# Dense matrix products split up and set apart, with a new order of tasks and of PSUM banks

## What was changed

The attention output becomes four tasks, each of half the sum over heads for one half of the rows, and the state space output two, one for each half of the rows. Both still write the same bank as before, and signal after the last part. The parts are placed among other tasks. The order of tasks changes on all four computing engines, and so does the table of bank places. The tasks s3 and o of chunk 2 move from the end of a step to the start of the next. The three products of the second feed-forward (keys, receptance, values) stood in a row behind transposes; receptance now comes first, the transposes for block n-1 stand ahead of keys, and a1(3) between keys and values. No product, element operation or transfer is added or dropped. The matmul part of the diff:

```diff
 PLACES_OF = [
-    [(0, ("qkv", 0)), (0, ("qkv", 8)), (0, ("gbc", 3)), (0, ("mask", 3)), (1, ("bc", 2)), (0, ("A1", 0)), (1, "wo"),
-     (2, ("ing", 0)), (0, ("Hs0", 1)), (2, ("y", 1)), (0, ("S2", 2)), (0, ("A1", 3)), (0, ("S2", 3))],
...
+    [(1, ("S3", 3)), (0, ("qkv", 6)), (1, "ms"), (0, ("gbc", 1)), (0, ("mask", 1)), (0, ("S1", 1)), (2, ("in", 2)),
+     (0, ("O", 0)), (0, ("O", 1)), (2, ("r", 4))],
...
 
-            def attention_out(n):
-
-                if n == 0:
-                    pe.wait_ge(*late_ready.at(0, 2))
-                for g in range(4):
-                    pe.wait_ge(*drained(("bc", g), n))
-                pe.wait_ge(*fill("wo", n))
-                for j in range(NJ):
-                    for i in range(NT):
-                        mm = pe.matmul(psum("wo")[:, j * D:(j + 1) * D], oT[:, i, j * P:(j + 1) * P], w_o[:, i, :],
-                                       start=i == 0, stop=i == NT - 1)
-                mm.then_inc(full_sem("wo"), 1)
+            def attention_out(part, n):
+
+                if part == 0:
+                    if n == 0:
+                        pe.wait_ge(*late_ready.at(0, 2))
+                    for g in range(4):
+                        pe.wait_ge(*drained(("bc", g), n))
+                    pe.wait_ge(*fill("wo", n))
+                j = part // 2
+                for i in range(part % 2 * NT // 2, (part % 2 + 1) * NT // 2):
+                    mm = pe.matmul(psum("wo")[:, j * D:(j + 1) * D], oT[:, i, j * P:(j + 1) * P], w_o[:, i, :],
+                                   start=i == 0, stop=i == NT - 1)
+                if part == 2 * NJ - 1:
+                    mm.then_inc(full_sem("wo"), 1)
 
             def ffn_receptance(L, m):
 
@@ -650,133 +654,154 @@
                     mm = pe.matmul(psum(use)[:, e * BT:(e + 1) * BT], w_c[:, 2 * v + e, :], h3[:], start=True, stop=True)
                 mm.then_inc(full_sem(use), 1)
 
-            def ssm_out(m):
-
-                pe.wait_ge(*gated3.at(m, 2))
-                pe.wait_ge(*fill("out", m))
-                for j in range(NJ):
-                    for e in range(NE):
-                        mm = pe.matmul(psum("out")[:, j * D:(j + 1) * D], yT[:, e, j * P:(j + 1) * P], w_out[:, e, :],
-                                       start=e == 0, stop=e == NE - 1)
-                mm.then_inc(full_sem("out"), 1)
+            def ssm_out(j, m):
+
+                if j == 0:
+                    pe.wait_ge(*gated3.at(m, 2))
+                    pe.wait_ge(*fill("out", m))
+                for e in range(NE):
+                    mm = pe.matmul(psum("out")[:, j * D:(j + 1) * D], yT[:, e, j * P:(j + 1) * P], w_out[:, e, :],
+                                   start=e == 0, stop=e == NE - 1)
+                if j == NJ - 1:
+                    mm.then_inc(full_sem("out"), 1)
 
             def step(n):
                 newest, one_back, two_back = at_work(n)
                 m, l = n - 1, n - 2
+                if one_back:
+                    s3(2, m)
+                    a2(3, m)
                 if newest:
                     transposes("xt1", n, xn1, 1)
                 if one_back:
-                    a2(3, m)
+                    o(2, m)
                 if newest:
                     gates(n)
+                if one_back:
+                    s3(3, m)
+                if newest:
                     qkv(0, n)
                     qkv(1, n)
                     qkv(2, n)
                     qkv(3, n)
-                if one_back:
-                    s3(3, m)
-                if newest:
                     qkv(4, n)
+                if one_back:
+                    o(3, m)
+                if newest:
                     qkv(5, n)
-                if one_back:
-                    o(3, m)
-                if newest:
-                    turn("kt", keys, 1, n)
                     qkv(6, n)
                     qkv(7, n)
-                if two_back:
-                    ffn_keys(2, l)
-                if one_back:
-                    head_means(m)
-                if newest:
+                    turn("kt", keys, 1, n)
                     qkv(8, n)
                     qkv(9, n)
+                if two_back:
+                    ffn_keys(2, l)
+                if newest:
+                    qkv(11, n)
                     qkv(10, n)
+                if one_back:
+                    head_means(m)
+                    new_state(3, m)
+                if two_back:
+                    ffn_receptance(2, l)
+                if newest:
                     decay_columns(n)
                     spread("gbc", g2, 1, n)
+                if two_back:
+                    ffn_values(2, l)
+                if newest:
                     spread("gbc", g2, 0, n)
-                    qkv(11, n)
+                if one_back:
+                    spread("bc", sc2, 3, m)
+                if newest:
                     spread("gbc", g2, 3, n)
+                if one_back:
+                    spread("bc", sc2, 0, m)
+                    spread("bc", sc2, 2, m)
+                if newest:
+                    spread("gbc", g2, 2, n)
+                    s1(0, n)
+                    add_mask(0, n)
+                if one_back:
+                    spread("bc", sc2, 1, m)
+                if newest:
                     add_mask(1, n)
-                    spread("gbc", g2, 2, n)
-                if two_back:
-                    ffn_receptance(2, l)
-                    ffn_values(2, l)
-                if newest:
+                    add_mask(2, n)
+                    turn("vt", values, 2, n)
                     add_mask(3, n)
-                    add_mask(2, n)
-                    add_mask(0, n)
-                    turn("vt", values, 2, n)
-                if one_back:
-                    new_state(3, m)
-                    spread("bc", sc2, 0, m)
-                if newest:
-                    s1(0, n)
-                if one_back:
-                    spread("bc", sc2, 2, m)
+                if one_back:
+                    attention_out(0, m)
                 if newest:
                     s1(1, n)
-                if one_back:
-                    spread("bc", sc2, 1, m)
-                    spread("bc", sc2, 3, m)
+                if two_back:
+                    transposes(("xt", 3), l, xn, 3)
                 if newest:
                     s1(2, n)
+                if one_back:
+                    attention_out(1, m)
+                if newest:
                     a1(0, n)
+                if two_back:
+                    ssm_in(0, l)
+                    ssm_in(1, l)
+                if one_back:
+                    attention_out(2, m)
+                if two_back:
+                    ssm_in(2, l)
+                if newest:
+                    s2(0, n)
+                if two_back:
+                    ssm_in(3, l)
+                if newest:
                     new_state(0, n)
-                    s2(0, n)
-                if one_back:
-                    attention_out(m)
-                if two_back:
-                    transposes(("xt", 3), l, xn, 3)
-                if newest:
                     a2(0, n)
+                if one_back:
+                    attention_out(3, m)
+                if two_back:
+                    ssm_gate_in(0, l)
+                    ssm_b(l)
+                if newest:
                     a1(1, n)
                     s3(0, n)
                 if two_back:
-                    ssm_in(0, l)
+                    ssm_c(0, l)
+                    ssm_c(1, l)
                 if newest:
                     s2(1, n)
                 if two_back:
-                    ssm_in(1, l)
-                    ssm_in(3, l)
-                    ssm_in(2, l)
-                    ssm_gate_in(0, l)
                     ssm_gate_in(1, l)
                 if newest:
                     o(0, n)
                     a2(1, n)
                 if two_back:
-                    ssm_b(l)
+                    ssm_out(0, l)
                 if newest:
                     new_state(1, n)
                 if two_back:
-                    ssm_c(0, l)
-                    ssm_c(1, l)
+                    ssm_out(1, l)
                 if newest:
                     s3(1, n)
                     a1(2, n)
                     o(1, n)
-                if two_back:
-                    ssm_out(l)
-                if newest:
+                    new_state(2, n)
                     s2(2, n)
-                    new_state(2, n)
+                if two_back:
+                    transposes(("xt", 4), l, xn, 4)
+                if newest:
                     s1(3, n)
                     a2(2, n)
                 if two_back:
-                    transposes(("xt", 4), l, xn, 4)
+                    ffn_receptance(4, l)
+                if one_back:
+                    transposes(("xt", 2), m, xn, 2)
+                if two_back:
+                    ffn_keys(4, l)
                 if newest:
```

(124 more changed lines are left out.)

141 lines of the change are left out of this document (55 added, 86 removed), and 8 rows, old and new, of the table PLACES_OF.

## The program it belongs to

```python
x = x + attention(layernorm(x), ...)     # 16 query heads, 4 key heads of 64, gated recurrence
x = x + ffn(layernorm(x), ...)           # r * (relu(k)^2 @ W_v)
x = x + state_space(layernorm(x), ...)   # W_in, convolution, scan, gate, W_out, layernorm
x = x + ffn(layernorm(x), ...)

# attention, one time step of one head
d = jnp.exp(gt)[..., None, None]
Hkk = d * Hkk + kt[..., :, None] * kt[..., None, :]
Hkv = d * Hkv + kt[..., :, None] * vt[..., None, :]
xq = qt
for _ in range(2):
    xq = qt - 0.25 * jnp.einsum('bhk,bhkl->bhl', xq, Hkk)
ot = jnp.einsum('bhk,bhkv->bhv', xq, Hkv)
# end of attention, and of the state space layer
return o.reshape(Bx, Tx, HQ * HV) @ Wo
y = jnp.einsum('btc,dc->btd', y, W_out)
```

## Where the time went without the edit

| | before |
|---|---|
| median time, 3 runs | 947.71 us (946.75 to 947.98) |
| profiled execution: its own time | 948.64 us |
| profiled execution: span of the slowest core | 946.6 us (cores 932.7 to 946.6) |
| mean granted TensorE clock, cores 0 to 7 | 0.854, 0.848, 0.850, 0.852, 0.870, 0.871, 0.863, 0.864 |
| TensorE (PE) busy | 842.0 us, 89% of the span |
| weight loads (PEld) busy | 657.6 us, 69% |
| VectorE (DVE) busy | 523.4 us, 55% |
| ScalarE (ACT) busy | 398.4 us, 42% |
| GpSimd (POOL) busy | 390.9 us, 41% |

### Its profile

How to read it: one execution, slowest core, us unless ns; L and a number is a source line. 1 busy time by engine, 2 the same in 40 slices (tenths; PEclk the granted TensorE clock), 3 DMA queues, 4 the chain that set the end, 5 groups by cost and what they waited for, 6 DMA issues and landing times. The chain is left out here.

```text
span 946.6 us, 18534 instructions; the slowest of 8 cores (932.7 to 946.6 us)
## 1 busy us (share of the span) xinstructions
PE 842.0 (89%) x7256; PEld 657.6 (69%) x7256; DVE 523.4 (55%) x1194; ACT 398.4 (42%) x733; POOL 390.9 (41%) x403
## 2 busy tenths in 40 slices
PE   4799999999899999999899998999899999884564
PEld 3667677777686867868686866878687776663453
DVE  4756875855576454755576544856476454333132
ACT  5715704923374304833375314833357133232211
POOL 2284386265334353156433354254452553112211
PEclk9599899999988887899887888889987887777775
DMA  8100000000000000000000000000000000000000
GB/s 236 57 1 2 1 12 2 2 12 1 12 2 1 12 1 13 1 12 1 13 1 1 13 1 12 2 1 13 1 13 1 1 1 1 13 0 1 11 1 11
DMA packets 9109, 11.76 MB, mean 12 GB/s; under 512 B 2192, under 2 KB 7056, under 8 KB 8896
## 3 DMA queue, kind: packets, MB, share of 16 engines
q1 hardware_dynamic: 9024, 10.58, 3.7%
HBM read 8.48 MB, written 2.10 MB: 11 GB/s over the span
## 5 line engine op out<-in xcount | busy, mean ns | idle before, releaser
L1139 DVE SCALAR_TENSOR_TENSOR y<-bank,w_conv,y 128x256 f32<-128x256 f32 x288 | 117.3, 477 | 13.7 <-ACT y L861 12.9
L491 PE MATMUL bank<-Pb,kv 64*64 64x256 f32 x768 | 114.3, 422 | 5.4 <-issue 2.9
L810 ACT ACTIVATE xn<-xres,ln_nb,ln_rs 128x256 f32<-128x256 f32 x48 | 26.3, 598 | 195.3 <-POOL ln_nb L1504 195.3
L1544 POOL TENSOR_TENSOR qE<-qT,expG 128x512 f32<-128x512 f32 x32 | 41.4, 1293 | 111.8 <-ACT qT L881 98.7
L1231 DVE SCALAR_TENSOR_TENSOR x<-bank,qT 128x512 f32<-128x512 f32 x64 | 43.6, 690 | 72.3 <-PE bank L496 68.3
L491 PEld LDWEIGHTS bank<-Pb,kv 64*64 64x64 f32 x768 | 51.6, 143 | 43.0 <-issue 23.9
L1222 DVE TENSOR_TENSOR Pb<-bank,M 128x512 f32<-128x512 f32 x96 | 63.7, 683 | 23.9 <-PE bank L479 20.9
L1589 POOL TENSOR_TENSOR Hst<-Hst,expG 128x1024 f32<-128x1024 f32 x28 | 53.7, 1916 | 47.3 <-PE bank L496 41.4
L479 PE MATMUL bank<-x,kT 128*128 128x256 f32 x256 | 72.3, 415 | 0.9 <-DVE x L1231 0.9
L936 ACT ACTIVATE expG<-bank 128x512 f32<-128x512 f32 x32 | 19.0, 592 | 124.3 <-PE bank L496 112.4
L419 PE MATMUL bank<-xT_hi,w_qkv_lo 128*128 128x260 f32 x192 | 64.0, 333 | 7.7 <-DVE y L1139 4.8
(11 more groups left out here) (170 smaller groups left out, 1969.9 us busy)
## 6 DMA issues: line engine op xcount, KB each, us to landing
xin<-in_x SPq DMA_DIRECT2D x8, 256.0 KB, 2.8
out_x<-xres SPq DMA_DIRECT2D x8, 256.0 KB, 2.2
w_o<-in_w_o SPq DMA_DIRECT2D x1, 1024.0 KB, 7.8
expG<-in_w_qkv SPq DMA_DIRECT2D x3, 256.0 KB, 5.0
oT<-in_w_qkv SPq DMA_DIRECT2D x3, 256.0 KB, 5.5
uT<-in_w_in SPq DMA_DIRECT2D x1, 512.0 KB, 9.7
sg<-in_w_in SPq DMA_DIRECT2D x1, 512.0 KB, 9.4
w_out<-in_w_out SPq DMA_DIRECT2D x1, 512.0 KB, 9.2
```

What stands on the lines that cost most here:

```text
L491: mm = pe.matmul(psum(use)[hs, p * REP * CT:(p + 1) * REP * CT], kv[hs, n % 2, p, t, m, :], Pb[hs, Pi, p * REP:(p + 1) * REP, :], start=p ...
L1139: ins = dve.scalar_tensor_tensor(acc, psum(("qkv", c))[:, i + 1:i + 1 + BT], w_conv[:, c, i:i + 1], acc, ALU.mult, ALU.add)
L1544: return pool.tensor_tensor(dst[:], src, expG[:, :, t * CT:(t + 1) * CT], ALU.mult)
```

## Forecast, written ahead of the run

TensorE was taken to bound the kernel, with its clock as what varies: 947.7 - 30 (falls avoided) - 10 (the new order) gives about 908 us, 8 times in 10 between 862 and 956 us.

## On the chip

The kernel now needs 8.4% less time.

| | before | after |
|---|---|---|
| median time | 947.77 us (946.75 to 947.98, 4 runs) | 868.01 us (864.79 to 869.32, 4 runs) |
| ratio | | 0.9157 (95% interval 0.9124 to 0.9189) |
| profiled execution: its own time | 948.64 us | 868.44 us |
| its slowest core's span | 946.6 us | 866.5 us |
| mean granted clock, cores 0 to 7 | 0.848 to 0.871 | 0.951 to 0.958 |

What follows compares the result with a forecast made beforehand.

Steps and rivals of the forecast that it cites:

- the long falls start in the run of keys, receptance and values of the second feed-forward: This run, after an idle gap of 2.89 us and transposes, was held for the trigger of TensorE's fall to 0.81.
- The direction: Whole kernel: faster by over 0.2% at 0.70, within 0.2% at 0.07, slower by over 0.2% at 0.23.
- I count on one to two avoided: Of three falls of TensorE's clock, one to two avoided; 30 us taken off in the sum.
- average activity stays or rises: TensorE's average activity would not drop with the change, the ground for not counting on all three falls avoided.
- The price of one stretch: Each avoided fall of TensorE's clock to 0.81 was to be worth about 28 us.
- near 865: Time in us claimed for the kernel if all three falls of TensorE's clock were avoided.
- The gain of the order: Shrinking the 2.89 us gap ahead of the transposes, 5 to 15 us over six steps; 10 us in the sum.
- Splitting the attention output alone should bring little: The longest run, 8.57 us at 0.81, stood near 635 us with the clock at 1.00; little gain from splitting it.

Runs made afterwards that it cites:

- the control: Kernel after with the second feed-forward's receptance products computed twice, all tasks left in place: 889.64 us against 909.52 us of the kernel before, ratio 0.9824.

## Review

### Why the prediction was right or wrong

**The main cause.** The kernel before spent three stretches of 161 us at 0.81 of the TensorE clock on each core (in the last steps the third of cores 4 to 7 ran out, and cores 0 to 3 began a fourth); the profiled kernel after has none on any core. On a chip where both were run and the kernel before had one execution without a sign of such a stretch, that one took 898.0 us and the kernel after 868.5 us; on the first chip the kernel before took 947.8 us and the kernel after 868.0. So of the 79.8 us, about 50 are the avoided lower clock (947.8 - 898.0) and about 30 the fewer waits and stays at half clock (898.0 - 868). The 50 compares two chips, and two things bear it out. In one execution of the kernel before on another chip, the four cores with mean clocks of 0.840 to 0.854 took 941 to 955 us and the other four, at 0.940 to 0.952, took 890 to 896 us. And in the first chip's trace a step of the kernel before took 112.5 us at 0.81 and 100.4 us at full clock (but for its last 8 us), against 95.2 us in the kernel after. What in the new order keeps the clock up is not shown.

**What was right.** That TensorE bounds the middle steps, that its clock and not its work is what varies, and that the long falls start in the run of keys, receptance and values of the second feed-forward. In the kernel before, all 24 falls of the eight cores before 800 us came 4.1 to 6.9 us after the keys product began, and so did the long falls traced in two other kernels. (That the first comes in the first step with this task holds for cores 0 to 3 only; on cores 4 to 7 it came a step later, at 352 to 354 us.) The direction was right, and the time, 868.0 us, is inside the range of 862 to 956, near its fast end.

**The step that failed: "I count on one to two avoided", taken as one in the sum.** All three stretches were avoided, on all eight cores; the sum allowed 30 us for them, and they were worth about 50. The prediction argued that average activity stays or rises. It did rise (TensorE busy 97% of a step, 92.24 of 95.23 us, against 95% at full clock before), and the clock stayed at 1.00.

**The price of one stretch was too high.** It was set at 28 us (161 us less 19% would be 30). In fact a step was 12 to 14 us longer at 0.81, where 19% of its 112.5 us is 21, and the three stretches together cost about 50 us, 17 each. At full clock the same step has idle time and half-clock time that the slower clock in part absorbs: idle was 4.8 us in a step at full clock and 3.4 us at 0.81. The third stretch also reached into the last steps, where TensorE mostly waits. The errors have opposite signs. With all three stretches at its own 28 us and its own 10 us for the order, the sum gives 854 us (the prediction wrote "near 865", which leaves the 10 out): it would have been near 868 by luck, with a price too high and a gain of the order too low.

**The gain of the order was too low.** It was put at 10 us, by the 2.9 us gap alone. Measured are about 30 us, 4 to 6 us in each middle step. Of the 6.0 us between two steps without any moment at 0.81, 3.7 us are less idle time (2.0 of them this gap, which fell from 2.9 to 0.9 us) and 2.3 us less busy time, while the mean clock rose from 0.98 to 1.00; 3 us at half clock in the step before account for 1.5 of the 2.3. Such a stay can follow the gap, which is then paid a second time: behind 2.9 us of idle the clock of core 7 went to 0.50 for 3 us at 346 us. The Trainium skill, "TensorE: Matmul & The Clock Gate", section "What's actually happening", says that the array's clock is halved when it has been idle; the trace agrees there, while on core 0 the same gap at 240 us left it at 1.00.

**"Splitting the attention output alone should bring little" missed.** In the new order the parts fill waits: with the output whole again the kernel took 896.6 us, a step 98.2 us instead of 95.2. In the old order the same split made the kernel slower, 973.9 us against 903.8 on the same chip, since the task set between the parts was not ready for 4.8 us. The reason given for the step, that the output ran at 1.00 once and so is no trigger, does not hold either. With the output whole in the new order, all eight cores fell to 0.81 for 4 to 15 us at the end of their last one. With only the feed-forward run parted in the old order, every fall between 120 and 800 us, 22 on six cores, came 6.0 to 7.8 us after the output's first product, and lasted 3 to 15 us. What remains is that none of the stretches of 161 us was seen to start there.

**What stays open.** The run of feed-forward products as the cause is not shown. Where the three products stood in one run of 7.5 us again in the kernel after, one execution of six had a stretch at 0.81, the same as the control with the same work spread out; on that chip eight of eleven executions of the kernel before had a core under 0.93. The idle gap is not the cause by itself either: with it filled by small matmuls, in the kernel before, a stretch began all the same. Between 120 and 800 us every fall in the traces began 4 to 8 us after the start of one of the two longest runs of plain float32 products, and the change breaks up both. But in the old order with the output split, two cores fell for 3 us at 869 us, some 5 us after the output's last 22 products; and one execution of four of the kernel after on another chip had cores 0 to 3 at 0.875 to 0.916 with both runs broken up, and it was not traced. What decides between 3 us and 161 us at 0.81, and what, together with which chip, made three long stretches in every run of the first chip, was not found. Both runs whole again in the kernel after, or run and gap together, were not tried.

### What to carry to other kernels

Where TensorE is busy all the time, look at the granted clock before the waits: a step of one program took 100.4 us or 112.5 us by the clock alone, and with the same products in another order the slow steps were gone or rare. Judge such a change on more than one chip, read the clock of all cores over the whole span, since dips of 3 to 15 us vanish in a mean, and separate clock from order by comparing single steps at equal clock. And move tasks on all engines together: the end of the new order on TensorE alone cost 41 us, because one product then waited 4.4 us a step for VectorE, and took 3.75 us in place of 1.89 at half clock behind that gap.

### What was not expected of the hardware

- The long stays at the lower clock have nearly one length: 161 to 162 us in every complete stretch of the kernel before, ended under full load, then 52 to 59 us without it before the next one, or 29 us on cores 2 and 3 in the last steps (the stretch of the kernel with its gap filled has 159 us). But there are short ones too, 3 to 15 us, also ended under full load, and those came at the end of the attention output.
- It goes by pairs of cores. In the kernel before with its idle gap filled, cores 4 and 5 were at 0.81 and cores 6 and 7 of the same die stayed at 1.00; with the run put into the kernel after, only cores 2 and 3 fell. The windows from 357 to 385 us of cores 4 and 6 in the former:

```profile
357.00:385.00 28.00, 27.45 (x304) 23.60 (x302) 20.23 (x54) 18.30 (x34) 8.79 (x10) 0.81 0.03 11
...
357.00:385.00 28.00, 25.52 (x310) 21.49 (x308) 21.16 (x58) 19.74 (x39) 8.87 (x10) 1.00 0.03 11
```

- The same kernel took 947.8 us on one chip and 897 to 931 us on three others in 36 of 37 runs, while the kernel after took 868.0 and 868.5 us (medians) on two.
